# Early weights in a transfer of their own, and a selector built by ScalarE in four pieces

### What is the reference?

```python
h = tok_ref(x, W, b)                         # 36 rows from patches
h = concatenate([h, txt_ref(x_txt, ...)], 1) # 77 rows from tokens
h = h + attn_ref(layernorm(h), ...)          # two selective scans, merged
h = h + ffn_ref(layernorm(h), ...)           # product keys, gather, attention

def txt_ref(tokens, ...):
    mask = (tokens != 0)
    x = emb[tokens]
    x = x + fast_memory(x, mask, W_upd, b_upd, W_f, b_f, decay)
    x = ln(x, norm_g, norm_b)
    for i in range(4):
        h = ln(x, ln_g[i], ln_b[i])
        x = x + gelu(h @ W1[i] + b1[i]) @ W2[i] + b2[i]
    return x @ head_W + head_b
```

### What does the change do?

The `wide` weights are reordered so that those of the first stages form its first 995 of 7345 columns (509 KB of fp32 by their count, which leaves 3251 KB of rounded 3761). This part and `slim` go on a semaphore `early_in`; the rest goes after the patches and tokens of sample 0, on `weights_in`, for which TensorE waits before the first hidden layer and VectorE and ScalarE before the first scan stage. The tokens of a sample are loaded ahead of its patches. The two halves of `pick_key`, which GpSimd wrote, become four quarters of 64x2048 elements, which ScalarE writes after the embedding copy and after the gelus of the first three layers of sample 0.

```diff
+EARLY = [('ident', DM), ('mean128', DM), ('w_upd', DM), ('w_f', DM), ('w_x', 2 * 128), ('w_out', 2 * E),
+         ('ln_g', LAYERS), ('ln_b', LAYERS), ('b1', LAYERS * FC), ('b2', LAYERS), ('a_log', 2 * NS),
+         ('own_row', 2 * NS)] + [(c, 1) for c in COLS]
+WIDE = EARLY + [('w1', LAYERS * FC * DM), ('w2', LAYERS * FC * DM), ('head_w', E), ('tok_w', KC * E),
...
         @block.sync
         def _(sp):
-            sp.dma_start(wide[:, :], wide_d).then_inc(weights_in, 16)
-            sp.dma_start(slim[:, :], slim_d).then_inc(weights_in, 16)
+            early = sum(n for _, n in EARLY)
+            sp.dma_start(wide[:, 0:early], wide_d[:, 0:early]).then_inc(early_in, 16)
+            sp.dma_start(slim[:, :], slim_d).then_inc(early_in, 16)
             token_rows = tokens.rearrange("(b o) t -> b o t", o=1)
 
             def load(b, p):
+                sp.dma_start(tok_i[:, p, :], token_rows[b].to_broadcast([128, NT])).then_inc(tok_in[p], 16)
                 sp.dma_start(xin[:, p, :, :], x[b]).then_inc(x_in[p], 16)
-                sp.dma_start(tok_i[:, p, :], token_rows[b].to_broadcast([128, NT])).then_inc(tok_in[p], 16)
 
             load(0, 0)
+            sp.dma_start(wide[:, early:WIDE_N], wide_d[:, early:WIDE_N]).then_inc(weights_in, 16)
             load(1, 1)
...
         @block.gpsimd
         def _(g):
-            g.wait_ge(weights_in, 32)
+            g.wait_ge(early_in, 32)
...
             g.wait_ge(setup_g, 2)
-            g.tensor_copy(pick_key[0:NK, :, :].rearrange("p m (i j) -> p (m i) j", i=2),
-                          ident[0:NK, 0:NK].unsqueeze(2).to_broadcast([NK, NK, NK])).then_inc(setup_g, 1)
-            g.wait_ge(setup_g, 3)
-            g.tensor_copy(pick_key[NK:128, :, :].rearrange("p m (i j) -> p (m i) j", i=2),
-                          ident[NK:128, NK:128].unsqueeze(1).to_broadcast([NK, NK, NK])).then_inc(setup_g, 1)
-            g.wait_ge(setup_g, 4)
...
         @block.scalar
         def _(a):
-            a.wait_ge(weights_in, 32)
+            a.wait_ge(early_in, 32)
...
+            def pick_quarter(i):
+                o, m = i // 2 * NK, i % 2 * NK // 2
+                own = ident[o:o + NK, o:o + NK]
+                if o == 0:
+                    own = own[:, m:m + NK // 2].unsqueeze(2).to_broadcast([NK, NK // 2, NK])
+                else:
+                    own = own.unsqueeze(1).to_broadcast([NK, NK // 2, NK])
+                a.activation(pick_key[o:o + NK, m // 2:m // 2 + NB // 2, :].rearrange("p m (i j) -> p (m i) j", i=2),
+                             own, ACT.Copy).then_inc(pick_a, 1)
...
                 a.activation(xe[:, :], text_bank[:, 0:NT], ACT.Copy).then_inc(*text_a.of("embed"))
+                if first(b):
+                    pick_quarter(0)
...
                     a.preload_act_table_set(LOG_EXP)
+                    if first(b) and i < LAYERS - 1:
+                        pick_quarter(1 + i)
...
                     var(i)
                     yield
+                    if first(b) and i == 0:
+                        t.wait_ge(weights_in, 16)
                     t.wait_ge(*text_v.at(b, f"h{i}"))
...
                 if first(b):
-                    t.wait_ge(setup_g, 4)
+                    t.wait_ge(setup_g, 2)
+                    t.wait_ge(pick_a, 4)
                 t.wait_ge(*den_v.at(b, "counts"))
```

More of the change, by code:

```diff
@@ L55 @@
 COLS = ['b_upd', 'b_f', 'norm_g', 'norm_b', 'decay', 'eps', 'iota']
[L56 to L61, removed]
+EARLY = [('ident', DM), ('mean128', DM), ('w_upd', DM), ('w_f', DM), ('w_x', 2 * 128), ('w_out', 2 * E),
+         ('ln_g', LAYERS), ('ln_b', LAYERS), ('b1', LAYERS * FC), ('b2', LAYERS), ('a_log', 2 * NS),
+         ('own_row', 2 * NS)] + [(c, 1) for c in COLS]
+WIDE = EARLY + [('w1', LAYERS * FC * DM), ('w2', LAYERS * FC * DM), ('head_w', E), ('tok_w', KC * E),
+                ('conv_w', 2 * TAPS), ('conv_b', 2), ('b_dt', 2), ('skip_d', 2), ('pk_keys', 4 * 4 * NK),
+                ('causal', T), ('iota16', TOP), ('iota64', NK), ('lend', T + LEND - 1), ('head_base', GP),
+                ('own_head', H), ('wo', H * E)]
 SLIM = [('emb', DM), ('mean64', E), ('w_in', 2 * 2 * DM), ('w_dt', 2 * DM), ('merge', 2 * E),
@@ L294, in fused_embed_kernel @@
         topf = row_bank[1][0:T, 0:2 * PAIRS].rearrange("t (q h s) -> t q h s", q=2, h=H)
-        weights_in = sem("weights_in")
+        weights_in, early_in, pick_a = sem("weights_in"), sem("early_in"), sem("pick_a")
         dense_in = sem("dense_in")
@@ L446, in _ @@
             v.memset(e_parts[:, :, 0:1, :], 0.0)
-            v.wait_ge(weights_in, 32)
+            v.wait_ge(early_in, 32)
             v.tensor_scalar(a_neg[:, :], W('a_log'), LOG_MAX, None, ALU.min).then_inc(setup_v, 1)
@@ L513, in mix @@
             def mix(b, p, k):
+                if first(b):
+                    v.wait_ge(weights_in, 16)
                 yield
@@ L920, in mix @@
             def mix(b, p, k):
+                if first(b):
+                    a.wait_ge(weights_in, 16)
                 a.wait_ge(*text_p.at(b, "stream"))
@@ L1070, in _ @@
         def _(t):
-            t.wait_ge(weights_in, 32)
+            t.wait_ge(early_in, 32)
             def mm(o, lhsT, rhs, start=True, stop=True):
```

### What does the profiler show before the change?

How to read it: one execution, slowest core, us unless ns; L and a number is a source line. 1 busy time by engine, 2 the same in 40 slices (tenths; PEclk the granted TensorE clock), 3 DMA queues, 4 the chain that set the end, 5 groups by cost and what they waited for, 6 DMA issues and landing times.

```text
span 8157.2 us, 143645 instructions
## 1 busy us (share of the span) xinstructions
PE 6592.7 (81%) x42008; PEld 5898.4 (72%) x42008; DVE 6573.1 (81%) x23048; ACT 2629.4 (32%) x7114; POOL 6033.5 (74%) x6344
## 2 busy tenths in 40 slices
PE   5888888888888888888888888888888888888885
PEld 4777777777777777777777777777777777777774
DVE  5888888888888888888888888888887888888882
ACT  3333333332332333323323323333333233233230
POOL 1777777777777777777777777777777777777776
PEclk7667666667667666676676676676766766766766
DMA  1222222222222222222222222222222222222221
GB/s 42 54 55 56 55 55 56 54 55 56 55 55 55 55 55 55 55 56 54 55 55 55 55 56 55 55 55 55 55 54 55 55 55 55 56 54 55 55 53 46
DMA packets 233706, 444.10 MB, mean 54 GB/s; under 512 B 118976, under 2 KB 131264, under 8 KB 232640
## 3 DMA queue, kind: packets, MB, share of 16 engines
q0 software_dynamic: 202752, 415.64, 19.5%
q1 hardware_dynamic: 22784, 16.10, 0.9%
q10 hardware_dynamic: 7296, 1.85, 0.1%
HBM read 431.33 MB, written 1.85 MB: 53 GB/s over the span
## 4 chain that ended last, share of the span: by engine, by line
POOL 67%; issue 22%; DVE 5%; PE 4%; ACT 1%; POOLq 0%; DMA 0%; DVEq 0%; SPq 0%; ACTq 0%
POOL G L431 67%; PE head_bank L1074 1%; PE row_bank L1074 1%; PE text_bank L1074 1%; PE wide_bank L1074 1%; DVE state L569 1%; PE hidden_bank L1074 0%; PE mix_bank L1074 0%; DVE dt L598 0%; DVE topi L657 0%; DVE left L645 0%; DVE topi L658 0%; DVE dense_w L809 0%; DVE state L732 0%; DVE state L728 0%
## 5 line engine op out<-in xcount | busy, mean ns | idle before, releaser
L431 POOL DMA_INDIRECT G<-table,rows x6336 | 6024.0, 951 | 2079.2 <-issue 1928.5
L1074 PE MATMUL head_bank<-spread,G 128*128 128x128 f32 x12672 | 1929.3, 320 | 243.3 <-DMA G<-table,rows 243.3
L1074 PEld LDWEIGHTS head_bank<-spread,G 128*128 128x128 f32 x12672 | 1863.6, 235 | 267.0 <-issue 265.2
L1074 PE MATMUL row_bank<-bc_parts,own_row 128*128 128x113 bf16 x4096 | 538.7, 292 | 377.7 <-DVE state L579 280.6
L1074 PEld LDWEIGHTS row_bank<-bc_parts,own_row 128*128 128x128 bf16 x4096 | 365.1, 135 | 543.9 <-DVE state L579 371.4
L1074 PE MATMUL text_bank<-hid,wide 128*128 128x77 f32 x2048 | 401.3, 357 | 349.1 <-ACT hid L911 349.1
L1074 PEld LDWEIGHTS text_bank<-hid,wide 128*128 128x128 f32 x2048 | 355.4, 262 | 396.1 <-ACT hid L911 395.9
L1074 PE MATMUL head_bank<-dense_w,dense_tab 128*128 128x113 f32 x4096 | 613.0, 324 | 0.4 <-issue 0.4
L1074 PEld LDWEIGHTS head_bank<-dense_w,dense_tab 128*128 128x128 f32 x4096 | 609.3, 241 | 1.2 <-issue 1.2
L865 ACT ACTIVATE sq<-cen 128x77 f32<-128x77 f32 x320 | 86.7, 271 | 1585.4 <-DVE cen L499 1581.7
L809 DVE SCALAR_TENSOR_TENSOR dense_w<-row_bank,e1T 128x226 f32<-128x226 f32 x1024 | 396.5, 387 | 131.2 <-PE row_bank L1074 129.4
(11 more groups left out here) (231 smaller groups left out, 12889.8 us busy)
## 6 DMA issues: line engine op xcount, KB each, us to landing
G<-table,rows POOLq DMA_INDIRECT x6336
xin<-patches SPq DMA_DIRECT2D x64, 108.0 KB
wide<-wide_w SPq DMA_DIRECT2D x1, 3761.0 KB, 13.3
tok_i<-tokens SPq DMA_DIRECT2D x64, 38.5 KB
dense_tab<-table SPq DMA_DIRECT2D x2, 1024.0 KB, 21.6
fused<-res ACTq DMA_DIRECT2D x64, 28.2 KB
slim<-slim_w SPq DMA_DIRECT2D x1, 528.5 KB, 15.4
```

The lines of the kernel that those rows point to most:

```text
L431: g.indirect_dma_start(out=G[:, j, :], out_offset=None, in_=table, in_offset=bass.IndirectOffsetOnAxis(ap=rows[:, p, t:t + 1], axis=0)).th ...
L1074: return t.matmul(o, lhsT, rhs, start=start, stop=stop)
```

### What were the times without the change?

| what | value |
|---|---|
| median of 3 runs | 8161.18 us (8160.99 to 8167.56) |
| profiled execution, and its span | 8159.01 us, 8157.2 us |
| busy share PE, DVE, ACT, POOL | 81%, 81%, 32%, 74% |
| chain that ended last, by engine | POOL 67%, issue 22%, DVE 5%, PE 4%, ACT 1% |
| L431, the 6336 gathers on POOL | 6024.0 us busy, mean 951 ns |
| `wide` transfer | 3761.0 KB, issued at 0.75 us, 13.3 us to landing |
| `slim` transfer | 528.5 KB, issued at 1.20 us, 15.4 us to landing |
| DVE L471 (mask, 128x77), the op after `onehot` | 0.18 us |
| POOL L414 (`pick_row`) | 16.97 us to 18.86 us |

### What did the forecast say?

The prediction took the kernel as bound by GpSimd's gathers, untouched by the change; 10.5 and 6.8 us saved before them made 17.3, perhaps 0.5 given back, so 8161.2 - 17 = 8144 us, 8 times in 10 between 8138 and 8154.

### Faster or slower?

The kernel needs nearly the same time, 0.2% less.

| | kernel before | changed kernel |
|---|---|---|
| median, 22 runs each | 8163.64 us (8158.13 to 8168.05) | 8146.18 us (8140.86 to 8150.52) |
| ratio of the two, 95% interval | | 0.998 (0.9974 to 0.9986) |
| profiled execution, its span | 8159.01 us, 8157.2 us | 8145.61 us, 8143.8 us |

What follows compares the result with a forecast made beforehand.

Steps and rivals of the forecast that it cites:

- The whole lies ahead of the first gather, and the steady turns do not change: First 70 us, only sample 0's text running: the saving there moves everything after it forward once; steady turns stay unchanged.
- The start would move from 16.56 to 6.0 us, saving 10.5 us: Kernel start: early weights and slim, 1.06 MB, reached at about 5 us by the rates, 6.0 with allowances; saves 10.5 us.
- VectorE is held by GpSimd's copies; without them 6.8 us are saved: Token cast and one-hot, 3.65 and 3.62 us, would cost about 0.25 us each without the pick_key copies; saves 6.8 us.
- The other weights would land at 17 to 18 us, before the first hidden layer at 19.5: First hidden layer at 19.5 us: other weights land at 17 to 18 us, so the wait is nearly free.
- ScalarE's pieces would take 2 to 3 us each and might cost some tenths: ScalarE, first text: quarters of 2048 columns take 2 to 3 us in gaps of 2.92 us, perhaps costing some tenths each.
- 17.3 and 0.5 given back: First hidden layer: the sum of savings is 17.3 us less, with perhaps 0.5 us given back.
- the forecast's bound of 0.2%: Whole time: 8144.9 us divides faster by over 0.2% (chance 0.54) from within 0.2% (0.42).
- The rival: Repeated turns: changed interleaving costs half a microsecond in each of 64, 32 us less 17 gained, 8176 us; slower: chance 0.04.

### Why was the prediction right, and which term was off?

The outcome: 8146.18 us against 8163.64 before, 17.5 us less, where 8144 us and 17 us were forecast. The main cause is that the chain of steps of sample 0's text, behind which the first gather waits, runs 16 us earlier: the first gather was issued at 158.63 us instead of 174.76. Two parts make this up, and each was measured alone. With the early weights in a transfer of their own, and nothing else changed but the order of tokens and patches, the first gather came 9.44 us earlier; with only the selector moved from GpSimd to ScalarE, 7.01 us.

1. *The whole lies ahead of the first gather, and the steady turns do not change.* Right. From first to last gather it took 7953.6 us before and 7956.4 after, 2.8 us more, where single executions of four other kernels with changes ahead of the first gather took 7955.0 to 7956.9, and 951 ns is the mean of a gather in both.

2. *The start would move from 16.56 to 6.0 us, saving 10.5 us.* This term was mis-sized. The start moved to 7.51 us and saved 9.05. The failing step was to read the landing of both early transfers off the rates of a trace in which what moved first was mostly `wide`, 128 partitions high (3.85 of the 4.42 MB moved until it landed at 14.05 us), with about 1 us added for landing and for `slim`. That the two are 497.5 + 528.5 KB of 1024 bytes, 1.05 MB and not 1.06, changes nothing here. The early part of `wide` did land at 4.9 us; `slim`, 64 partitions high, held the start until 7.5. With 368.5 KB less of `slim` ahead, the start came at 5.67 us. That is some 205 GB/s for these bytes, an estimate that leaves out what else moved in the queue, while the rates that were read were 301 to 501. That the number of partitions is the reason was not tried by itself.

3. *VectorE is held by GpSimd's copies; without them 6.8 us are saved.* Right, to a tenth. Start to first hidden layer fell by 6.82 us with the selector change alone, where the loads were those of before; with the load change alone the cast of the tokens and the one-hot kept their 3.65 and 3.62 us, which with the selector change alone were 0.20 and 0.25. Coincident ends were the evidence that was read before, and the runs show the dependence: with GpSimd's two copies put later and nothing else changed, the cast and the one-hot took 0.20 and 0.25 us, and the scan which then met a copy took 2.14 us instead of 0.32. The statement was too wide: not every VectorE operation is held. Three with one input from TensorE's bank, beside the same copies, were not, nor were three on a single column, with their input in memory, beside the copy that builds `pick_row` (0.15 to 0.16 us each).

4. *The other weights would land at 17 to 18 us, before the first hidden layer at 19.5.* Right for the weights: they landed at 17.9, and the layer began at 21.0, late by what the start was late. The idle time ahead of it is 1.44 us in each of the three kernels with the added wait and 1.35 in each of the three without, so the wait costs 0.09 us, though its data had landed 3 us before.

5. *ScalarE's pieces would take 2 to 3 us each and might cost some tenths.* They took 1.9 us and cost nothing: each ended 1.0 us or more ahead of the next square, ScalarE's next step on the chain.

6. *The end.* At the first hidden layer the terms measure 9.05 + 6.82 - 0.09 = 15.78 us, where the forecast had 17.3 and 0.5 given back. At the first gather the gain was 16.13 us, 0.9 less than the 17 forecast. The 17.5 us between the medians agree with both, since the interval of the ratio runs from 11 to 21 us. That 17.5 came so close to 17 is therefore in part luck and no proof of the sum's terms; the traces are. The interval, 0.14% to 0.26%, also leaves open on which side of the forecast's bound of 0.2% the gain lies. The rival, that the new start would cost half a microsecond in each of the 64 repeated turns, 32 us in all, did not come: the two traces differ by 2.8 us from first to last gather.

### What carries over to other kernels?

In a kernel whose end is set by a long steady stage, look at what the first item of that stage waits for, and walk the chain back to the start: here the 15.8 us saved at the first hidden layer all reached the first gather, though they are 0.2% of the time. Order the first transfers by need, and size each by its own rate, since the slowest of those waited for sets the start. Where a short VectorE operation ends just when a GpSimd operation ends, suspect a hold, and test it by moving the GpSimd work: here to an engine with a gap, which gave 6.8 us at the first hidden layer, or to a later moment, where it met one VectorE operation that was held and three that were not, which gave 5.15 us at the first gather.

### What did the runs show of the hardware that was not expected?

- For a short spell near the start TensorE ran faster, in some executions at another place than in others. In the kernel with 368.5 KB less of `slim` ahead, eight 128x77 matmuls took 1.12 us at 22.92 us, and eight such matmuls 1.96 us before and 1.99 after it. The granted clock in that trace was 1.00 until 24.5 us, 0.66 from there to 30 us, 0.50 or 0.51 from 30 to 90, and 1.00 again from 95 to 100. In the changed kernel the same eight matmuls took 1.99 us at this place, and the granted clock was still 1.00 at 95 us. So a granted 1.00 stood beside the slower matmuls, and it is not a measure of what they ran at in this stage. The spell explains most of why the first gather gained 2.86 us over the changed kernel where the first hidden layer had gained 1.83: from the first to the second hidden layer it took 8.26 us against 9.63, 1.37 less, and 0.34 of this was lost again further on. With the load change alone a spell fell between the second and the third, 9.06 us against 9.66; of such size are the differences between single traces at the first gather.
- GpSimd was not slowed where VectorE was held: a pick_key copy took 3.59 or 3.60 us in every kernel that had it, whether the VectorE operation beside it was a cast, a scan or one that was not held.
